# Moving a projection, a residual sum and a bias in the last stage of a decoder block

### Which function is being tuned?

```python
attn = jnp.transpose(ctx, (0, 2, 1, 3)).reshape(B, L, D_MODEL) @ W_cross_out
x = x + attn
nx = _ln(x, ln3_scale, ln3_bias)
ffn = jax.nn.relu(nx @ W1 + b1) @ W2 + b2
return x + ffn
```

### What was edited?

TensorE issues the two parts of the projection of half n + 1 behind the blocks 3 and 4 of the first product instead of behind block 7. VectorE takes the context's low part behind block 0 instead of block 2, and the residual adds behind the low parts of blocks 4 and 5; statistics and normalisation stay behind block 7. The second product waits for the low parts one by one during its first token tile instead of for all eight ahead of it. GpSimd adds the last bias when the normalisation is done instead of when the residual is. The store of the very last half is made in two parts of 256 KB, each behind its add. The rest of the diff moves waits and arguments to fit.

```diff
--- before.py
+++ after.py
@@ -302,6 +302,9 @@
         early_slots_x = [[]] * EARLY_FROM_X + [
             [(x // XA.MT, x % XA.MT) for x in range(2 * XA.MT * i // n_slots_x, 2 * XA.MT * (i + 1) // n_slots_x)]
             for i in range(n_slots_x)]
+
+
+        PROJECT_AT = (3, 4)
 
         LAG = 2
         TAIL = LAG + 1
@@ -597,8 +600,11 @@
                     if left > hf:
                         sp.wait_ge(E.xn_done, 2 + 2 * n + 4)
                         load_c(b + 1 + hf, 1 - hf)
-                    sp.wait_ge(y_done, 2 + 2 * n + 2)
-                    sp.dma_start(tokens(out, b, hf), xn[:, hf]).then_inc(y_stored[hf], 16)
+
+                    for t0, t1 in ((0, TT),) if left or not hf else ((0, 2), (2, TT)):
+                        sp.wait_ge(y_done, 2 + 2 * n + t1 // 2)
+                        sp.dma_start(tokens(out, b, hf)[:, t0:t1],
+                                     xn[:, hf, t0:t1]).then_inc(y_stored[hf], 16)
                     if left:
                         load_x(E, x1_dram, b + 1, hf)
 
@@ -609,7 +615,7 @@
             store_e(B - 2, 1)
             store_e(B - 1, 0)
             for hf in range(2):
-                sp.wait_ge(y_stored[hf], 16 + 16 * B)
+                sp.wait_ge(y_stored[hf], 16 + 16 * B + 16 * hf)
 
 
         @block.tensor
@@ -886,26 +892,32 @@
             def dense_e(b, more):
                 for hf in range(2):
                     n = 2 * b + hf
+                    ahead = hf == 0 or more
                     pe.wait_ge(nxT_low, 2 * n + 2)
                     for f in range(FC):
                         pe.wait_ge(h_evac, 2 + FC * n + f - 1)
                         product(bank[:, f % 2], [(w1_hi[:, k, P * f:P * f + P], w1_lo[:, k, P * f:P * f + P],
                                                   nT_hi[:, hf, k, :], nT_lo[:, hf, k, :]) for k in range(KC)]
                                 ).then_inc(h_ready, 1)
-                    pe.wait_ge(XA.acc_free, 2 + 2 * 4 * B)
-                    if hf == 0 or more:
-                        for i in range(2):
-                            project_e(b + hf, 1 - hf, i)
+                        if f in PROJECT_AT and ahead:
+                            pe.wait_ge(XA.acc_free, 2 + 2 * 4 * B)
+                            project_e(b + hf, 1 - hf, PROJECT_AT.index(f))
                     pe.wait_ge(w_low, 3)
-                    pe.wait_ge(h_lo, HRING + FC * n + FC)
+
+
+                    def part_in(f):
+                        pe.wait_ge(h_lo, HRING + FC * n + f + 1)
+
                     for i in range(2):
                         pe.wait_ge(y_done, 2 + 2 * n + i - 1)
                         for t in range(2 * i, 2 * i + 2):
+                            if t == 0:
+                                part_in(0)
                             last = product(bank[:, 6 + i, D * (t % 2):D * (t % 2) + D],
                                            [(hT_hi[:, f, P * t:P * t + P], hT_lo[:, f, P * t:P * t + P], w2_hi[:, f, :], w2_lo[:, f, :])
-                                            for f in range(FC)])
+                                            for f in range(FC)], (lambda f: part_in(f + 1)) if t == 0 else None)
                         last.then_inc(f_ready, 1)
-                        if i == 0 and (hf == 0 or more):
+                        if i == 0 and ahead:
                             transposes(E, n + 1, 1 - hf, 2)
 
             pe.wait_ge(XA.exp_done, XA.SB + 4 * 4 * B * XA.NS)
@@ -1099,6 +1111,8 @@
                     dve.sem_inc(a.oC_ready[hf], 1)
 
             def moments(ph, src, n, hf):
+                if src is xn:
+                    dve.wait_ge(ph.xn_done, 2 + 2 * n + 2)
                 for t in range(TT):
                     last = dve.bn_stats(stats[:, hf, t, :], src[:, hf, t, :])
                 last.then_inc(ph.stat_done, 1)
@@ -1263,19 +1277,18 @@
                 dve.tensor_tensor(lo[:, :, :], w[:, :, :], hi[:, :, :].bitcast(F32), ALU.subtract).then_inc(w_low, 1)
 
 
-            def residual(ph, b, hf, o_bank, per):
+            def residual(ph, b, hf, i, o_bank, per):
                 n = 2 * b + hf
                 dve.wait_ge(ph.x_in[hf], per * b + per)
-                for i in range(2):
-                    dve.wait_ge(ph.o_ready, 2 * n + i + 1)
-                    dve.tensor_tensor(xn[:, hf, 2 * i:2 * i + 2, :], xt[:, hf, 2 * i:2 * i + 2, :],
-                                      bank[:, o_bank + i, :].rearrange("p (t d) -> p t d", t=2), ALU.add).then_inc(ph.xn_done, 1)
-                dve.wait_ge(ph.xn_done, 2 + 2 * n + 2)
-                moments(ph, xn, n, hf)
+                dve.wait_ge(ph.o_ready, 2 * n + i + 1)
+                dve.tensor_tensor(xn[:, hf, 2 * i:2 * i + 2, :], xt[:, hf, 2 * i:2 * i + 2, :],
+                                  bank[:, o_bank + i, :].rearrange("p (t d) -> p t d", t=2), ALU.add).then_inc(ph.xn_done, 1)
 
             def sums_c(b, hf):
                 dve.wait_ge(x1_stored[hf], 16 * b + 16)
-                residual(C, b, hf, 4, 32)
+                for i in range(2):
+                    residual(C, b, hf, i, 4, 32)
+                moments(C, xn, 2 * b + hf, hf)
 
             def ahead_c(step):
 
@@ -1323,9 +1336,9 @@
                     dve.tensor_tensor(nT_lo[:, hf, k, :], nxT[:, hf, k, :], nT_hi[:, hf, k, :].bitcast(F32),
                                       ALU.subtract).then_inc(nxT_low, 1)
 
-            def sums_e(b, hf, o_bank=4):
+            def sums_e(b, hf, i, o_bank=4):
                 dve.wait_ge(y_stored[hf], 16 * b + 16)
-                residual(E, b, hf, o_bank, 16)
+                residual(E, b, hf, i, o_bank, 16)
 
             def ahead_e(step):
 
@@ -1336,7 +1349,9 @@
                 if step == 2:
                     context_low(0, 0)
                 if step == 4:
-                    sums_e(0, 0, 2)
+                    for i in range(2):
+                        sums_e(0, 0, i, 2)
+                    moments(E, xn, 0, 0)
                 if step == 6:
                     dve.wait_ge(XA.pv_done, PROBS_STEPS + (4 * B - 2) * XA.NS)
                     normalize(E, xn, 0, 0)
@@ -1349,13 +1364,16 @@
             def dense_e(b, more):
                 for hf in range(2):
                     n = 2 * b + hf
+                    ahead = hf == 0 or more
                     for f in range(FC):
                         dve.wait_ge(h_hi, FC * n + f + 1)
                         dve.tensor_tensor(hT_lo[:, f, :], hT[:, f % HRING, :], hT_hi[:, f, :].bitcast(F32), ALU.subtract).then_inc(h_lo, 1)
-                        if f == 2 and (hf == 0 or more):
+                        if f == 0 and ahead:
                             context_low(n + 1, 1 - hf)
-                    if hf == 0 or more:
-                        sums_e(b + hf, 1 - hf)
+                        if f > PROJECT_AT[0] and f - PROJECT_AT[0] <= 2 and ahead:
+                            sums_e(b + hf, 1 - hf, f - PROJECT_AT[0] - 1)
+                    if ahead:
+                        moments(E, xn, n + 1, 1 - hf)
                         normalize(E, xn, n + 1, 1 - hf)
                         scaled_low(n + 1, 1 - hf)
                     dve.wait_ge(xb_ready, n + 1)
@@ -1519,7 +1537,7 @@
 
             def biased_e(n, hf):
                 deviation(E, n, hf)
-                pool.wait_ge(E.xn_done, 2 + 2 * n + 2)
+                pool.wait_ge(E.nx_ready, n + 1)
                 pool.tensor_tensor(xt[:, hf], xn[:, hf], b2_sb[:, :].unsqueeze(1).to_broadcast([P, TT, D]),
                                    ALU.add).then_inc(xb_ready, 1)
```

### What did one profiled run look like?

How to read it: one execution, slowest core, us unless ns; L and a number is a source line. 1 busy time by engine, 2 the same in 40 slices (tenths; PEclk the granted TensorE clock), 3 DMA queues, 4 the chain that set the end, 5 groups by cost and what they waited for, 6 DMA issues and landing times.

```text
span 1094.6 us, 19991 instructions
## 1 busy us (share of the span) xinstructions
PE 1008.6 (92%) x7632; PEld 631.9 (58%) x7632; DVE 767.6 (70%) x1154; ACT 645.8 (59%) x1374; POOL 238.9 (22%) x452
## 2 busy tenths in 40 slices
PE   4887889999999999999999896999998999999997
PEld 4765555455555555555443563444443688888886
DVE  5757676999999999999522575688886754554552
ACT  5542226777777777777764221788887644433432
POOL 8321002333332333222332110011111111111110
PEclk9988998999999999999995997899999899999999
DMA  6896366343535453445015993445542111111100
GB/s 203 274 301 175 140 181 141 60 99 61 104 72 107 72 111 71 101 77 180 21 58 135 282 325 114 97 106 114 113 115 90 44 53 58 58 58 59 39 20 20
DMA packets 78639, 123.48 MB, mean 113 GB/s; under 512 B 11056, under 2 KB 52304, under 8 KB 73552
## 3 DMA queue, kind: packets, MB, share of 16 engines
q1 hardware_dynamic: 78544, 122.21, 42.9%
HBM read 71.96 MB, written 49.17 MB: 111 GB/s over the span
## 4 chain that ended last, share of the span: by engine, by line
PE 73%; DVE 16%; DMA 3%; ACT 3%; POOL 2%; SPq 2%; issue 1%; POOLq 0%; DVEq 0%; ACTq 0%
PE bank L784 18%; PE bank L765 17%; PE bank L653 11%; DVE mx L1128 8%; PE bank L635 6%; PE bank L636 6%; PE bank L637 6%; DVE nx_mem L1114 3%; PE bank L661 2%; PE bank L818 2%; PE bank L627 2%; DVE stats L1103 1%; PE bank L622 1%; ACT probs L1015 1%; DMA q_parts<-probs 1%
## 5 line engine op out<-in xcount | busy, mean ns | idle before, releaser
L1015 ACT ACTIVATE probs<-bank 128x512 f32<-128x512 f32 (+3 forms) x1024 | 457.1, 521 | 146.1 <-PE bank L765 141.1
L1128 DVE TENSOR_REDUCE mx<-bank 128x2 f32<-128x1024 f32 (+5 forms) x416 | 435.2, 1084 | 67.7 <-PE bank L653 35.9
L765 PE MATMUL bank<-q_st,k_st 64*128 64x512 f32 (+3 forms) x1024 | 302.2, 439 | 11.5 <-ACT probs L1015 8.0
L765 PEld LDWEIGHTS bank<-q_st,k_st 64*128 64x128 f32 x1024 | 141.8, 189 | 204.2 <-ACT probs L1015 180.6
L653 PE MATMUL bank<-k_st,q_st 62*128 62x154 f32 (+4 forms) x1280 | 232.0, 357 | 23.6 <-DVE mx L1128 21.1
L784 PE MATMUL bank<-probs,nx_mem 128*32 128x512 f32 (+3 forms) x2048 | 238.6, 544 | 0.1
L653 PEld LDWEIGHTS bank<-k_st,q_st 62*128 62x128 f32 x1280 | 147.6, 193 | 70.5 <-DVE mx L1128 61.1
L1459 POOL TENSOR_SCALAR_AFFINE_SELECT probs<-probs 128x256 f32<-128x256 f32 x256 | 104.4, 409 | 224.6 <-ACT probs L1015 224.3
L936 ACT CAST probs<-bank 128x512 fp32r<-128x512 f32 x48 | 28.2, 588 | 114.7 <-PE bank L627 58.7
L1468 POOL TENSOR_TENSOR oN<-oT,rs 128x256 f32<-128x256 f32 x64 | 40.7, 636 | 231.3 <-DVE rs L1212 231.3
L1207 DVE STREAM_TRANSPOSE oT<-bank 128x512 f32<-128x512 f32 x64 | 45.7, 714 | 55.9 <-PE bank L784 55.7
(11 more groups left out here) (119 smaller groups left out, 1316.4 us busy)
## 6 DMA issues: line engine op xcount, KB each, us to landing
xt<-in_x_dram SPq DMA_DIRECT2D x16, 512.0 KB, 6.3
q_parts<-probs SPq DMA_DIRECT2D x16, 512.0 KB, 6.4
k_parts<-probs SPq DMA_DIRECT2D x16, 512.0 KB, 3.6
q_st<-q_parts SPq DMA_DIRECT2D x32, 256.0 KB, 4.7
k_st<-k_parts SPq DMA_DIRECT2D x32, 256.0 KB, 6.4
qx_parts<-probs SPq DMA_DIRECT2D x16, 512.0 KB, 6.8
q_st<-qx_parts SPq DMA_DIRECT2D x32, 256.0 KB, 4.9
v_aug<-vst_mem SPq DMA_DIRECT2D x8, 544.0 KB, 4.5
```

The source lines that it names most:

```text
L765: pe.matmul(bank[:, m, 0:n], keys_of(a, v0)[rows, i // 2, P * kb:P * kb + P], q_st[w][rows, i // 2, lo:lo + n], start=True, stop=True).the ...
L1015: act.activation(probs[:, use % NPT, 0:n], bank[:, a.s_banks[use % a.SB], 0:n], ACT.Exp, scale=SCALE).then_inc(a.exp_done, 1)
L1128: dve.tensor_reduce(mx[:, par, part].rearrange("p (j y) -> p j y", j=2)[:, :, blocks.start:blocks[-1] + 1:blocks.step], banks[:, :, 0:len( ...
```

### What were the times without the change?

| | us |
|---|---|
| median of 3 runs | 1090.45 |
| lowest and highest of them | 1089.8, 1094.89 |
| the profiled execution: its own time | 1096.28 |
| its span, first to last instruction | 1094.6 |
| TensorE busy in the span | 1008.6 |
| VectorE, ScalarE, GpSimd busy | 767.6, 645.8, 238.9 |
| mean granted clock of TensorE, share of full | 0.951 |

### Did it help?

New time over old: 0.9934, so faster.

| | kernel before | changed kernel |
|---|---|---|
| median of 16 runs each, us | 1092.67 | 1085.38 |
| lowest and highest | 1084.87, 1096.36 | 1077.14, 1089.58 |
| profiled execution, span | 1094.6 | 1084.5 |
| last stage, from its first product to the end of the span | 235.8 | 227.1 |

The ratio is 0.9934, with a 95% interval from 0.9913 to 0.9956: 7.3 us between the medians, where the prediction had 7.4 less than 1090.45. Single runs of one kernel lie 12 us apart, so most of what follows is read from the last stage of the profiles, whose halves repeat within 0.3 us.

What follows compares the result with a forecast made beforehand. Bound: each half is a 10.77 us VectorE and GpSimd chain plus 17.6 us of TensorE work. Sum: +3.2 (halves) - 6.0 (clock) - 4.1 (last half) - 0.5 (store) = -7.4 us, from 1090.45 to 1083.0; range 1077 to 1089.

Steps and rivals of the forecast that it cites:

- the seven halves: Last-stage halves that carry work for the next: 3.2 us lost by the moves alone, 6.0 us regained from the clock.
- the end: Eighth half of the last stage: 4.1 us less from the block-by-block wait, 0.5 us from the split store.
- The bias add: GpSimd's add holds one of four VectorE normalisations; waiting for the normalisation saves 2.07 us a half, bounds 0 to 2.07.
- T to the transposes: From the projection's first matmul, after the first product, to TensorE's transposes: 10.77 us falls to 7.47 (-1.23 residual, -2.07 bias add).
- The projection's cost: Inside the first product, after four blocks: 2.87 us of matmuls plus 0.88 us waiting for the context's low part, each half.
- the restart of 0.25 us: Extra delay before TensorE's first matmul after a wait that ends on VectorE; part of the 0.88 us stall.
- A half: One half of the last stage at full clock: 7.47 + 6.69 + 10.91 + 2.87 + 0.88 = 28.82 us, against 28.37 before.
- The clock: TensorE's hole shrinks to 1.27 us, so no low-clock stretch: 4 x 1.51 = 6.0 us back; rival that it falls anyway 0.24.
- the split store: Very last store in two parts, so 256 KB instead of 512 follows the last add: gain 0 to 1.1, taken 0.5 us.
- the estimate of 0.13 us for each of seven: Possible cost of seven block-by-block waits in the second product, 0.9 us, 0.45 hidden; the forecast charged nothing.
- In the seven halves it is worth nothing: Block-by-block wait of the second product: no gain there, since TensorE finishes at T + 6.2, before transposes can start at T + 7.47.
- the slower rival: Normalisation stays long: 2.07 us more on each half's chain, hole 3.34 us, clock falls each half; +17.6 us, 1108 us; chance 0.07.

Runs made afterwards that it cites:

- the whole wait: Changed kernel, second product of the first seven halves waiting for all eight low parts again: ratio 1.0138 to the kernel before, median 1101.7 us.
- The two runs with the projection in the hole: Changed kernel, projection again behind block 7 and residual adds behind the last low part, run twice: ratios 0.9859 and 0.9761, medians 1072.2 and 1070.0 us.
- the two fastest versions: Changed kernel with projection and residual adds put back (0.9859, 0.9761); kernel before with only the bias add waiting for the normalisation (0.9801, 1072.5 us).
- the early context: Changed kernel with the context's low part ahead of all eight blocks on VectorE: ratio 0.9918 to the kernel before, median 1080.5 us.
- small edits: Kernel before with only the context's low part behind block 0, the block-by-block wait and the split last store: ratio 0.9940, stage 231.3 us.
- residual back: Changed kernel with the two residual adds behind the last low part again: ratio 1.0051 to the kernel before, stage 240.8 us.
- bias add back: Changed kernel with GpSimd's bias add waiting for the residual again, not the normalisation: ratio 1.0113 to the kernel before, median 1103.3 us.

### Why was the prediction right, point by point?

The forecast was 7.4 us less, and the medians are 7.3 us apart. That they agree to 0.1 us is luck: the interval of the ratio reaches from 4.8 to 9.5 us, and the forecast of 1083.0 us started from three runs with a median of 1090.45, where sixteen now give 1092.67. The terms are the better test. In the profile the stage is 8.6 us shorter (235.77 to 227.13): the seven halves won 3.9 where 2.8 were forecast (6.0 - 3.2), the end 4.8 where it was 4.6. The span is 10.0 us shorter; the other 1.4 us lie before the stage (its first product starts at 857.41 instead of 858.80). There the change reaches the normalisation and bias add of the first half, but in the kernel before the transposes that read it started 1.96 us after it was done (852.17 to 854.13), and the stage's start lies between 854 and 865 us in the profiles of this study, so this is not credited to the change.

- **The bias add** was the mechanism named: the held normalisation, 2.07 us. The trace after and two experiments show it. The Trainium skill states a mechanism ("SBUF — State Buffer", section "Who interferes with whom"): VectorE in a mode that uses two ports contends with GpSimd for a shared port pair, and whichever issues first gets the pair for the whole instruction; `tensor_scalar`, which the normalisation is, can enter such a mode. The rows agree with the order and the length: the add started 60 ns earlier, and the normalisation ended 0.15 us after it. Which mode the normalisation ran in, no run shows.
- **T to the transposes** was to be 7.47 us and is 7.41. The residual adds fit between the low parts, as costed; by the row at 902.12 the last low part ends at 903.41, T + 2.71.
- **The projection's cost** was to be 2.87 + 0.88 us. From first product to T it is 14.53 us (914.80 to 929.33), 3.62 more than before. The place of the stall and its cause were right, its size 0.64 in place of 0.88: the context's part ends at 920.80, 6.00 us into the half where 6.09 was forecast, and the matmul starts 0.10 us later. The step that missed is the restart of 0.25 us, taken from the last half. Of the 0.1 us that is left, 0.08 lies right behind that first matmul: the next one starts 0.20 us after it, not 0.12.
- **A half** was to be 28.82 us and is 28.64.
- **The clock** was to stay up in all seven halves, and did: 28.64 against a mean of 29.24. The 3.9 us that the seven halves won (204.7 to 200.8) are the clock's, not the work's: at full clock a half got 0.27 us longer.
- **The end** was to give 4.6 us and gave 4.8 (31.1 to 26.3). From the last low part to the last add it is 9.35 us (forecast 9.23). From there to the end of the span it is 3.3 us instead of 4.1, a gain of 0.8 for the split store where 0.5 was taken.

One rival to the bias add's hold stands in none of the experiments: that the two meet only because both read `xn`. The first stage of the kernel before answers it. There, beside GpSimd's subtraction on other tiles, two normalisations take 2.76 us, where one alone takes 0.40:

```profile
49.11 2.65 POOL L1406 TENSOR_TENSOR nxT_lo<-nxT,nxT_hi 128x512 fp32r<-128x512 f32 x2 [2.86 <-ACT nxT_hi L947]
...
49.15 2.76 DVE L1114 TENSOR_SCALAR nx_mem<-xt,mv,rstd 128x256 f32<-128x256 f32 x2
```

The changed kernel still has ten such normalisations, of 1.3 to 1.5 us each, in its first stage; what they cost there no run shows.

In the second product of the last half the terms whose low parts were there keep their 0.12 us across the wait, and their weight load starts with the matmul before; the two that had to wait show 0.22 us behind it, and their weight load (PEld) starts with their own matmul:

```profile
1070.83 0.28 PE L643 MATMUL bank<-nxT_hi,hT_hi 128*128 128x256 f32 x1
1070.95 0.28 PE L641 MATMUL bank<-nxT_lo,hT_hi 128*128 128x256 f32 x1
...
1071.93 0.39 PE L641 MATMUL bank<-nxT_lo,hT_hi 128*128 128x256 f32 x1
1072.15 0.28 PE L642 MATMUL bank<-nxT_hi,hT_lo 128*128 128x256 f32 x1
```

```profile
1070.83 0.19 PEld L641 LDWEIGHTS bank<-nxT_lo,hT_hi 128*128 128x128 f32 x1
...
1071.93 0.19 PEld L641 LDWEIGHTS bank<-nxT_lo,hT_hi 128*128 128x128 f32 x1 [0.19 <-DVE hT_lo L1370]
```

So a met wait costs nothing here, an unmet one 0.10 us in the spacing behind it, and the rows were the better guide than the estimate of 0.13 us for each of seven.

Two of the prediction's sentences were wrong without harm to the sum. One is "In the seven halves it is worth nothing", on the block-by-block wait: the sum's 7.47 us hold only where TensorE starts early, since with the whole wait, by the prediction's own figures, it is through at T + 2.97 + 5.75 = T + 8.72. So the share of this edit was booked under the others; taken out of the changed kernel it is 1.2 us a half, as the whole wait shows. The other is in the slower rival, that a longer hole would cost the clock in each half: 3.15 us of idle or more did so in three of seven.

And what the prediction worked out without drawing the conclusion: it found that by the moves alone the halves lose 3.2 us, since the projection leaves the cover of a wait. The two runs with the projection in the hole give that its price, for projection and residual adds together: 227.1 against 210.9 us of stage, 16 us in all.

**What stays open.** Which of the halves with 2 to 3 us of idle time lose the clock was not settled. And the runs of one kernel differ by 12 us or more; in the profiles the low stretches before the last stage differ as well, but no run isolates them.

### What carries over to other kernels?

Cost each edit against the chain that the other edits leave: here one changed wait made the chain so short that moving work out of its cover, right for the long chain, gave back 16 of the 20 us and more that the wait had won. Where one of several equal instructions on VectorE is six times longer than its sisters, look at what GpSimd started just before it; giving way there can be a one-line edit. And look whether the wait that you move work out of is still there when all is done: the two fastest versions here leave the projection and the residual adds where they were.

### What did the runs show of the hardware that had not been expected?

In these runs the clock did not fall more often the longer TensorE idled, from some 2 us on, though with seven halves a run a small rise would not show. Behind 1.13 to 1.44 us of idle ahead of the transposes it fell in none of 14 halves (the changed kernel and the early context); behind 1.97 us in four of seven (before), 1.98 to 2.25 in four (small edits), 2.45 to 2.74 in three (residual back), 2.66 ahead of the second product in five (whole wait), 3.15 to 3.44 in three (bias add back). Each fall costs 1.2 to 1.6 us, at all of these idle times. Ahead of the stage's first product TensorE idled 1.28 to 1.82 us in the ten profiles; behind the 1.82 the clock fell (bias add back), behind the others it did not.

A wait that ends on VectorE does not have one price: 0.25 us to the first matmul in the last half of the kernel before, 0.10 us ahead of the projection in the changed one, 0.06 us ahead of its transposes (908.05 to 908.11). What sets it was not settled.
